# Layer norms of three stages of a gated cross-attention block: the inverse root by a power on GpSimd with one refinement on VectorE

### What does this kernel compute?

```python
def _layernorm(x, axis=-1, eps=1e-05):
    m = jnp.mean(x, axis=axis, keepdims=True)
    v = jnp.var(x, axis=axis, keepdims=True)
    return (x - m) / jnp.sqrt(v + eps)

x = x + tanh(g_xattn[0]) * L0_xattn(ctx, _layernorm(x), ...)   # resampler: keys of context and x, 8 heads of 128
x = x + tanh(g_ffn[0])   * L0_ffn(_layernorm(x), ...)          # 64 experts, 8 chosen, and 2 shared ones, silu
x = x + tanh(g_xattn[1]) * L1_xattn(_layernorm(x), ctx, ...)   # 16 heads of 16, causal over 154 keys
x = x + tanh(g_ffn[1])   * L1_ffn(_layernorm(x), ...)          # quantized linear, conv of 3, silu, quantized linear
```

### What was edited?

VectorE no longer takes a reciprocal of the root. GpSimd raises the variance to the power -0.5, from a constant tile, and VectorE refines that with three dependent operations in place of four. ScalarE's roots and the table activations around them go, or become activations of another function at another place.

```diff
--- before.py
+++ after.py
@@ -68,6 +68,18 @@
     own.link(dve.scalar_tensor_tensor(r, root, 1.5, r, ALU.add, ALU.mult))
 
 
+def power_root(pool, S, tiles):
+
+    return pool.tensor_tensor(S.root[:, tiles], S.var[:, tiles], S.minus_half[:, tiles], ALU.pow)
+
+
+def newton_polish(own, dve, var, root, r):
+
+    own.link(dve.scalar_tensor_tensor(r, root, -0.5, root, ALU.mult, ALU.mult))
+    own.link(dve.tensor_tensor(var, r, var, ALU.mult))
+    own.link(dve.scalar_tensor_tensor(r, var, 1.5, root, ALU.add, ALU.mult))
+
+
 def moments(own, dve, S, tiles):
     for t in tiles:
         own.step(dve.bn_stats(S.st[:, t, :], S.xres[:, t, :]))
@@ -101,6 +113,7 @@
     st: object
     wraw: object
     moe_w: object
+    minus_half: object
 
     def col(self, name):
         lo, hi = COLS[name]
@@ -1069,7 +1082,7 @@
     own.wait()
     dve.tensor_scalar(S.var[:, :], S.mv[:, :, 1], EPS, None, ALU.add).then_inc(stats, 1)
     act_wait()
-    newton_rsqrt(own, dve, S.var[:, :], S.root[:, :], S.rstd[:, :])
+    newton_polish(own, dve, S.var[:, :], S.root[:, :], S.rstd[:, :])
     for t in range(ALL):
         dve.tensor_scalar(z[:, t, :], S.xres[:, t, :], S.mv[:, t, 0:1], S.rstd[:, t:t + 1], ALU.subtract, ALU.mult).then_inc(made, 1)
 
@@ -1221,6 +1234,8 @@
         def _(pool):
             pool.memset(zeros[:, :].bitcast(F32), 0.0).then_inc(zeroed, 1)
             pool.memset(lgT[:, NT:], 0.0).then_inc(zeroed, 1)
+            pool.wait_ge(stats, 1)
+            power_root(pool, S, slice(0, ALL)).then_inc(rooted, 1)
             rw = S.col("rw").rearrange("p (k e) -> p k e", k=KT)
             pool.tensor_copy(rwh[:, :, :], rw).then_inc(rw_high, 1)
             pool.wait_ge(rw_high, 1)
@@ -1239,6 +1254,8 @@
                     X.pool_spread(pool, at // 2)
                 pool.wait_ge(w_high, u + 1)
                 pool.tensor_tensor(wl[:, u % NW, :], raw_of(u), wh[:, u % NW, :].bitcast(F32), ALU.subtract).then_inc(w_split, 1)
+            pool.wait_ge(stats, 2)
+            power_root(pool, S, slice(0, FIRST)).then_inc(rooted, 1)
 
         @block.scalar
         def _(act):
@@ -1252,10 +1269,8 @@
                     act.wait_ge(out_done, u - NW + 1)
                 act.activation(wh[:, u % NW, :], raw_of(u), ACT.Copy).then_inc(w_high, 1)
 
-            act.wait_ge(stats, 1)
-            act.activation(S.root[:, :], S.var[:, :], ACT.Sqrt).then_inc(rooted, 1)
+            act.activation(warm[:, :], tg, ACT.Silu)
             high(0)
-            act.activation(warm[:, :], tg, ACT.Silu)
             for u in range(1, AHEAD):
                 high(u)
             for i in range(3):
@@ -1304,9 +1319,7 @@
                 act.activation(yT[:, d, out_cols(0)], out_bank(d, 0), ACT.Identity, bias=sb2[:, d:d + 1]).then_inc(y_kept[0], 1)
             act.wait_ge(out_done, BLOCKS)
             act.activation(yT[:, 0, out_cols(1)], out_bank(0, 1), ACT.Identity, bias=sb2[:, 0:1]).then_inc(y_kept[0], 1)
-            act.activation(s5[:, 0:1], S.rstd[:, 0:1], ACT.Sqrt)
-            act.wait_ge(stats, 2)
-            act.activation(S.root[:, 0:FIRST], S.var[:, 0:FIRST], ACT.Sqrt).then_inc(rooted, 1)
+            act.activation(warm[:, :], tg, ACT.Exp)
             act.wait_ge(n_turned, 1)
             act.activation(X.xTh[:, :, token_part(0)], n_bank, ACT.Copy).then_inc(n_hi, 1)
 
@@ -1385,7 +1398,7 @@
                 if t == FIRST:
                     dve.wait_ge(stats, 2)
                     dve.wait_ge(rooted, 2)
-                    newton_rsqrt(own, dve, S.var[:, 0:FIRST], S.root[:, 0:FIRST], S.rstd[:, 0:FIRST])
+                    newton_polish(own, dve, S.var[:, 0:FIRST], S.root[:, 0:FIRST], S.rstd[:, 0:FIRST])
                     for i in range(FIRST):
                         dve.tensor_scalar(z[:, i, :], xres[:, i, :], S.mv[:, i, 0:1], S.rstd[:, i:i + 1], ALU.subtract, ALU.mult).then_inc(n_ready, 1)
             dve.wait_ge(y_added, ALL)
@@ -1683,7 +1696,7 @@
         ov = sb("ov", [P, 2, PAIR])
         o = sb("o", [P, 2, KT, 2, P])
         oh, ol = sb("oh", [P, 2, KT, PAIR], F32R), sb("ol", [P, 2, KT, PAIR], F32R)
-        tbo, warm = sb("tbo", [P, DIM]), sb("warm", [P, 1])
+        tbo = sb("tbo", [P, DIM])
         REST = slice(FIRST, ALL)
 
         hqh, hql = sb("hqh", [P, Q, C_HEADS], F32R), sb("hql", [P, Q, C_HEADS], F32R)
@@ -1749,6 +1762,8 @@
         @block.gpsimd
         def _(pool):
             pool.memset(ones[:, :], 1.0).then_inc(ones_set, 1)
+            pool.wait_ge(stats, 1)
+            power_root(pool, S, REST).then_inc(rooted, 1)
             pool.wait_ge(z_ready, ALL - FIRST)
             pool.wait_ge(tbo_made, 1)
             pool.wait_ge(q_split, 2 * KT)
@@ -1760,6 +1775,8 @@
                     pool.wait_ge(turned, 3 * (w - 1))
                 tail = p[:, w % 2, :, :].rearrange("p t (h j) -> p t h j", j=CTX)[:, :, :, CTX - C_TAIL:CTX]
                 pool.tensor_copy(pt[:, w % 2, :, :].rearrange("p t (h j) -> p t h j", j=C_TAIL), tail).then_inc(tail_kept, 1)
+            pool.wait_ge(f_stats, 1)
+            power_root(pool, S, slice(0, ALL)).then_inc(f_rooted, 1)
 
         @block.scalar
         def _(act):
@@ -1775,11 +1792,7 @@
                         act.activation(qA[r, 2 * h + e, q_cols(half)], q_out(h, half)[r, :], ACT.Copy, scale=float(C_DH) ** -0.5
                                        ).then_inc(q_high, 1)
 
-            q_highs(0, range(1))
-            act.wait_ge(stats, 1)
-            act.activation(S.root[:, REST], S.var[:, REST], ACT.Sqrt).then_inc(rooted, 1)
-            q_highs(0, range(1, KT))
-            act.activation(warm[:, :], tg, ACT.Exp)
+            q_highs(0)
             x_high(1)
             x_high(2)
 
@@ -1821,11 +1834,9 @@
                     act.activation(hp[:, :], ps[0:C_HEADS, WO, 0:CTX], ACT.Exp, bias=hmx[:, :], accum_out=hsum[:, :]).then_inc(h_exp, 1)
             keep_out(STEPS - 3)
             keep_turned(STEPS - 1)
-            act.activation(F.shift[:, :], F.inv[:, 0:1], ACT.Sqrt)
             keep_out(STEPS - 2)
             keep_out(STEPS - 1)
-            act.wait_ge(f_stats, 1)
-            act.activation(S.root[:, :], S.var[:, :], ACT.Sqrt).then_inc(f_rooted, 1)
+            act.activation(F.shift[:, :], F.inv[:, 0:1], ACT.Silu)
             out_high(1)
             act.wait_ge(f_shift, 1)
             act.activation(F.z[:, F_HALO, :], xres[:, TILES, :], ACT.Identity, bias=F.shift[:, :], scale=S.rstd[:, TILES:ALL]).then_inc(f_z, 1)
@@ -1854,7 +1865,7 @@
             q_lows(0, range(1))
             dve.wait_ge(stats, 1)
             dve.wait_ge(rooted, 1)
-            newton_rsqrt(own, dve, S.var[:, REST], S.root[:, REST], S.rstd[:, REST])
+            newton_polish(own, dve, S.var[:, REST], S.root[:, REST], S.rstd[:, REST])
             for t in range(FIRST, ALL):
                 normal(t)
 
@@ -2254,7 +2265,7 @@
 
 
         SHARED, REACH = (4, 7), 3
-        tg, warm = S.tg[:, 3:4], sb("warm", [P, 1])
+        tg = S.tg[:, 3:4]
         ps = ctx.enter_context(nc.psum_tensor("ffn_ps", [P, 8, CH], F32))
         SCALE, SPIN = 4, 7
 
@@ -2298,6 +2309,8 @@
         @block.gpsimd
         def _(pool):
             pool.memset(acc[:, :, OWN:], 0.0).then_inc(acc_set, 1)
+            pool.wait_ge(stats, 1)
+            power_root(pool, S, slice(2, TILES)).then_inc(rooted, 1)
             pool.wait_ge(acc_set, 1)
             for n, b in enumerate(SHARED):
                 left = acc[:, b % DEEP, 1:OWN + 1]
@@ -2317,10 +2330,7 @@
             act.wait_ge(sc_known, 1)
             lift(0)
             lift(1)
-            act.wait_ge(stats, 1)
-            act.activation(S.root[:, 2:TILES], S.var[:, 2:TILES], ACT.Sqrt).then_inc(rooted, 1)
             lift(F_HALO)
-            act.activation(warm[:, :], tg, ACT.Silu)
             x_high(0)
             act.wait_ge(sc_known, 2)
             lift(4)
@@ -2378,7 +2388,7 @@
             whole(1)
             dve.wait_ge(stats, 1)
             dve.wait_ge(rooted, 1)
-            newton_rsqrt(own, dve, S.var[:, 2:TILES], S.root[:, 2:TILES], S.rstd[:, 2:TILES])
+            newton_polish(own, dve, S.var[:, 2:TILES], S.root[:, 2:TILES], S.rstd[:, 2:TILES])
             for t in range(2, TILES):
                 dve.tensor_scalar(z[:, t + 1, :], xres[:, t, :], S.mv[:, t, 0:1], S.rstd[:, t:t + 1], ALU.subtract, ALU.mult).then_inc(z_ready, 1)
             whole(F_HALO)
@@ -2505,16 +2515,17 @@
         n = TILES + 1
         S = Shared(xres=sb("xres", [P, n, DIM]), ident=sb("ident", [P, P]), cols=sb("cols", [P, NCOLS]), rows=sb("rows", [P, NROWS]),
                    tg=sb("tg", [P, 4]), mv=sb("mv", [P, n, 2]), var=sb("var", [P, n]), root=sb("root", [P, n]), rstd=sb("rstd", [P, n]),
-                   st=sb("st", [P, n, 6]), wraw=sb("wraw", [P, 4 * 4 * P]), moe_w=sem("moe_w"))
+                   st=sb("st", [P, n, 6]), wraw=sb("wraw", [P, 4 * 4 * P]), moe_w=sem("moe_w"), minus_half=sb("minus_half", [P, n]))
         ident_set = sem("ident_set")
         with nc.Block() as block:
             @block.gpsimd
```

(5 more changed lines are left out.)

### What did one profiled run look like?

One profiled execution on the slowest core, in us unless ns is written; L12 is line 12 of the kernel. 1 busy time (PEld: TensorE's weight loads), 2 busy tenths in 40 slices (PEclk: granted clock), 3 DMA queues, 4 the chain that ended last, 5 costly groups with the idle time before them and its releaser, 6 DMA issues. The chain is left out here.

```text
span 494.4 us, 9296 instructions; the slowest of 8 cores (491.3 to 494.4 us)
## 1 busy us (share of the span) xinstructions
PE 464.8 (94%) x3504; PEld 433.1 (88%) x3504; DVE 331.4 (67%) x744; ACT 288.6 (58%) x576; POOL 140.3 (28%) x244
## 2 busy tenths in 40 slices
PE   7999899999999999999996999999999987998876
PEld 6588799999999999999996899999999976775764
DVE  3845768679776777677866443445655569678796
ACT  2644555555455545555545776655668847784673
POOL 0513113450213202001103285834874202000010
PEclk9899999999999999999997999999999999999998
DMA  6610041003010100000005634699565100000001
GB/s 178 210 42 2 1 139 33 1 1 139 1 33 1 33 2 12 0 1 13 1 1 141 207 62 147 188 271 232 175 203 146 44 0 2 2 2 1 1 1 42
DMA packets 13973, 33.54 MB, mean 68 GB/s; under 512 B 1999, under 2 KB 5545, under 8 KB 12393
## 3 DMA queue, kind: packets, MB, share of 16 engines
q1 hardware_dynamic: 13513, 32.56, 22.3%
q10 hardware_dynamic: 416, 0.39, 0.4%
HBM read 32.28 MB, written 0.66 MB: 67 GB/s over the span
## 5 line engine op out<-in xcount | busy, mean ns | idle before, releaser
L461 POOL COPY x_p<-x_p 128x26 f32<-128x26 f32 x64 | 11.1, 206 | 164.3 <-ACT x_p L557 164.3
L529 ACT ACTIVATE x_pth<-x_ps 128x512 fp32r<-128x512 f32 (+1 forms) x96 | 47.0, 528 | 17.4 <-PE x_ps L884 17.1
L682 DVE TENSOR_TENSOR x_ptl<-x_ps,x_pth 128x512 fp32r<-128x512 f32 (+1 forms) x96 | 50.2, 551 | 10.2 <-ACT x_pth L529 9.7
L1361 DVE TENSOR_TENSOR moe_gl<-moe_ps,moe_gh 128x514 fp32r<-128x514 f32 x40 | 27.8, 694 | 36.4 <-ACT moe_gh L1285 36.4
L738 DVE TENSOR_SCALAR_CACHE_REDUCE x_p<-x_ps 128x1182 f32<-128x1182 f32 x32 | 44.4, 1386 | 3.9 <-PE x_ps L896 2.3
L1412 PE MATMUL moe_ps<-moe_xh,moe_wh 128*128 128x258 f32 x160 | 45.9, 287 | 0.5 <-DVE moe_gl L1361 0.4
L884 PE MATMUL x_ps<-all_ident,x_p 128*128 128x128 f32 x320 | 45.8, 274 | 0.1
L1428 PE MATMUL moe_ps<-moe_gh,moe_wh 128*128 128x256 f32 (+1 forms) x160 | 45.3, 283 | 0.0
L1428 PE MATMUL moe_ps<-moe_gl,moe_wh 128*128 128x256 f32 (+1 forms) x160 | 45.4, 284 | 0.0
L1428 PE MATMUL moe_ps<-moe_gh,moe_wl 128*128 128x256 f32 (+1 forms) x160 | 45.3, 283 | 0.0
L1412 PE MATMUL moe_ps<-moe_xl,moe_wh 128*128 128x258 f32 x160 | 45.2, 282 | 0.0
(11 more groups left out here) (424 smaller groups left out, 1460.7 us busy)
## 6 DMA issues: line engine op xcount, KB each, us to landing
moe_gate<-moe_cw_rows SPq DMA_DIRECT2D x64, 128.5 KB, 6.0
all_wraw<-in_wmoe SPq DMA_DIRECT2D x5, 1024.0 KB, 7.3
moe_raw<-in_wmoe SPq DMA_DIRECT2D x5, 1024.0 KB, 6.8
x_early<-in_wf SPq DMA_DIRECT2D x4, 512.0 KB, 8.9
x_raw_kq<-in_wkq SPq DMA_DIRECT2D x7, 256.0 KB, 4.0
x_early<-in_xc SPq DMA_DIRECT2D x1, 1562.0 KB, 12.2
all_wraw<-in_wq SPq DMA_DIRECT2D x1, 1024.0 KB, 11.2
x_raw_v<-in_wv SPq DMA_DIRECT2D x4, 256.0 KB, 6.6
```

The source lines that it names most:

```text
L529: act.activation(turn_dst(pth, x, lo, hi), turn_src(x, g), ACT.Copy).then_inc(hi_done, 1)
L682: last = dve.tensor_tensor(turn_dst(ptl, x, lo, mid), turn_src(x, g)[:, 0:mid - lo, :], turn_dst(pth, x, lo, mid).bitcast(F32), ALU.subtract)
L1361: dve.tensor_tensor(halves(gl[:, u % 2, :]), hid(u), halves(gh[:, u % 2, :]).bitcast(F32), ALU.subtract).then_inc(g_split, 1)
```

### How long did it take before?

| what | us |
|---|---|
| median of the runs | 495.55 |
| the profiled execution | 496.18 |
| its span, slowest core | 494.4 |
| spans of the eight cores | 491.3 to 494.4 |
| busy: TensorE, VectorE, ScalarE, GpSimd | 464.8, 331.4, 288.6, 140.3 |

### Faster or slower?

About level: a run takes 0.3% more time than it did.

The kernel became slower by a little: 498.19 us (median of 36 runs) against 496.42 us (35 runs of before); the ratio of the two is 1.003, with a 95% interval of 1.0018 to 1.0042, that is 0.9 to 2.1 us. (The medians are over all runs; the ratio leaves out the few in which the cores of a die, or of both, showed a lower granted clock and the time was some per cent longer.) The profiled execution of the changed kernel took 496.94 us with a span of 495.1 us on its slowest core, core 3; before it was 496.18 us and 494.4 us, on core 5.

The account below looks back on a forecast made before the run. VectorE's serial chain (variance, root, refinement, normalized tiles, transposes) was taken to bound it, TensorE waiting. Terms: 0.1 + 3 x 0.2 = 0.7 us, from 495.55; weighting the slow-power rival put the forecast a little above: 495.0 us, between 494.2 and 496.9.

Parts of the forecast that it names:

- The reciprocal and the handing on to the next step, 0.2 us, leave VectorE's chain at each norm: At each of five norms, removing the reciprocal (0.19 us, about 0.04 to the next step) saves VectorE's chain some 0.2 us.
- A power of 2 to 5 columns takes about 0.3 us on GpSimd: At all five norms, GpSimd's power replaces ScalarE's root; estimated at 0.3 us from other two-operand operations, having no row itself.
- At the second, third and fifth norm other work of VectorE covers it: An addition of 0.48 us on VectorE hides the power at the second, others alike; each norm saves the full 0.2 us.
- At the first norm nothing hides it: At the norm opening the mixture of experts, the power is exposed: 0.3 - 0.2 = +0.1 us.
- At the fourth norm the saving is swallowed: At the norm closing the cross attention, VectorE then waits 0.49 us for ScalarE, so nothing is saved.
- A table load less on ScalarE gives perhaps 0.1 us in the cross attention: A 1.28 us load leaves ScalarE's path, but exponentials wait for VectorE's maxima, so perhaps 0.1 us is gained.
- The strongest way to the other side: Rival: GpSimd's power takes 1 us or more; four norms exposed, some 2 us in all, 497.5 us; no chance stated.

### Why was the prediction wrong?

The main cause: a power on GpSimd takes 0.72, 0.85 and 1.19 us for 2, 3 and 5 columns, where ScalarE's root took 0.21, and at three of the five norms VectorE has less work than that to put over it. They cost 0.36, 0.37 and 0.29 us, 1.0 us on every core, in a measured loss of 0.9 to 2.1 us. With a multiplication in the power's place (0.2 us, the same waits) the stretches of these three norms are together 0.55 us shorter than before the change; with the power made twice the kernel takes 0.9% more than before instead of 0.3%.

- *The reciprocal and the handing on to the next step, 0.2 us, leave VectorE's chain at each norm.* Right: with a multiplication for the power, the stretches of the second, third and fifth norm were 0.15, 0.20 and 0.20 us shorter than before.
- *A power of 2 to 5 columns takes about 0.3 us on GpSimd.* This is the step that failed: it took 0.72 to 1.19 us. The estimate was drawn as a straight line through a subtraction of 128 columns (0.46 us) and a product of 64 (0.29 us), with a little on top "for the harder operation". Those rows give a fixed part and 0.0026 us for a column; the power's column costs 0.16 us, some 60 times that. The fixed part was a fair guess for a plain operation: the multiplication took 0.2 us. The Trainium skill, GPSIMD Engine Reference, section 3.1, gives 4497 ns for an addition of 2048 columns, an estimate of 2.2 ns each, and the product and subtraction of this trace agree roughly, with 2.6 ns.
- *At the second, third and fifth norm other work of VectorE covers it.* Right in kind: the cover is 0.4 to 0.6 us, enough for 0.3 and not for 0.7 to 0.85. VectorE then stood for 0.51, 0.59 and 0.39 us.
- *At the first norm nothing hides it.* Wrong, in the kernel's favour: the prediction had TensorE waiting for VectorE's chain here, and it was not. VectorE stood for 1.31 us and the tiles came 1.02 us later, but TensorE was at its 24 constant transposes. In six cores of eight they ran for 5.35 us at half the full granted clock (1.2 of 2.4 GHz), until 1.2 us after the first tile was made even so; in the other two, at the full clock from the third microsecond on, they ended just as it was made. With this norm put back to ScalarE the kernel kept its loss (ratio to before 1.0031). The stretch from this variance to the first weight product stayed at 8.4 us in the cores at the half clock and grew from 7.3 to 7.5 us in the others.
- *At the fourth norm the saving is swallowed.* Right: 8.03 us to the next variance before and after; a power of 1.18 us was hidden too.
- *A table load less on ScalarE gives perhaps 0.1 us in the cross attention.* Nothing of it was seen. With the change the third norm's tiles came 0.35 us later, and the stretch to the fourth variance grew by 0.37; with the multiplication for the power, and the loads as in the change, they came 0.22 us earlier than before and it shrank by 0.20. VectorE sets both.

The strongest way to the other side, a slow power, was the right one, named and given too little weight. Its price, 2 us for 1 us a call, was put together from four exposed norms; three paid, with smaller powers. Of the difference between 495.0 and the measured 498.19, some 0.9 us is that before, too, came to 496.42 with 35 runs where it had been 495.55 with two.

What stays open: the mean span over all cores rose by 494.12 - 492.77 = 1.35 us, of which the stretches around the five norms place 1.0 to 1.2 (0 to 0.2, 0.36, 0.37, 0 and 0.29). The remainder was not looked into. The difference of the means has itself an uncertainty of about 0.2 us, an estimate from the scatter of the runs' means (standard deviations of 0.2 and 0.4 us, 13 and 34 runs).

### What carries over to other kernels?

An arithmetic function is priced by a row of the same function on the same engine; where the page has none, the range must hold the case in which it costs many times a multiplication, and that case must be summed with the same care as the likely one. For work handed to another engine, compare its duration with the work that the waiting engine has to put over it: here 0.4 to 0.6 us of cover hid a step of 0.2 us whole and a step of 0.7 us only in part. And a late result costs nothing while its consumer is still at filler work: look at what the consumer does before calling a wait exposed.

### What did the runs show of the hardware that had not been expected?

The power's cost on GpSimd goes by columns, 0.16 us each beside about 0.4 us, and is the same on the second of two calls made back to back (1.20 and 1.18 us), so it is no first-call cost.

At the first norm of the changed kernel two of VectorE's refinement steps took 0.23 and 0.31 us, against 0.15 to 0.17 us at the other norms (times of core 3). The first ran from 267.31 to 267.54 us, and GpSimd's cast beside it ended at 267.53; the other ran from 267.78 to 268.09, and GpSimd's subtraction ended at 268.06. Each ended with GpSimd's operation, and the step between, 267.58 to 267.75, which began ahead of the subtraction, took its 0.17. The Trainium skill, SBUF — State Buffer, section "SBUF: two separate sides", has VectorE's operations with two inputs in SBUF, and GpSimd's that read SBUF, share a port pair that the first to start holds for the whole instruction. The trace agrees, with 0.14 us lost on the longest. The power, put ahead of the cast and subtraction in GpSimd's program, moved them onto the refinement; before, they were nearly over by then, and with the first norm put back to ScalarE, which also brought them back to their earlier place, each of its three refinement steps took 0.17 us.
